# A graph network kernel: the rectified rows move from PSUM to SBUF, and two PSUM tiles stop sharing a bank

## The chip, the cores and the metric

The kernel runs on one core of a Trainium2 chip. The metric is the device time of one execution in microseconds (us), from start to end. All data is float32, indices are int32.

## The reference

Two layers of message passing over a graph with 12500 nodes of 96 features and 212500 edges sorted by destination node.

```python
# layer 0
m = relu(feat[src]) + 1e-7
ex = exp(m - seg_max[dst])
a = ex / segment_sum(ex, dst)[dst]
msg = segment_sum(a * m, dst)
x = layernorm(x + (feat + msg) @ W + b)
# layer 1, 8 heads of 12 features
q, k, v = x @ Wq + bq, x @ Wk + bk, x @ Wv + bv
s = exp(clip((k[src] * q[dst] / sqrt(12) * (edge_attr @ We + be)).sum(head), -5, 5))
h = segment_sum(v[src] * s, dst) / (segment_sum(s, dst) + 1e-6)
out = layernorm(x + h)
```

## The kernel before

The edges are cut into 1661 tiles of 128 edges (one per partition), and the tiles into 416 groups of four (`G = 4`, `NG = 416`). The nodes are cut into 98 tiles of 128 and 25 chunks of four tiles; about 17 groups of edges (`PER`) belong to a chunk, and a chunk's node work starts 4 groups (`LAG`) after its last edges. Every engine has its program written out by hand, with semaphores between the engines; nothing reorders it. An engine that waits for a semaphore holds up all that stands behind it in its own program.

Stage 1 (layer 0) runs over the 416 groups. GpSimd gathers the source rows of x with one indirect DMA per tile (`gather`, line 417): it reads the tile's 128 indices from the SBUF table `src_i` and issues the descriptors; the rows land in `xr`, a ring of 8 groups (`R0`). GpSimd may run up to 8 groups ahead (it waits for `s_relu`). ScalarE applies Relu (`relu_rows`, line 645) from `xr` into the PSUM tile `ps_relu` (banks 6 and 7, by parity of the group), and Exp with a global bias (`exp_rows`, line 652) from `ps_relu` into the first half of the SBUF tile `ex`. Its program puts the Relu of group g + 1 ahead of the Exp of group g. VectorE multiplies (`weigh_rows`, line 880): `(relu + 1e-7) * exp`, from `ps_relu` and `ex`, into the second half of `ex`. Directly behind it VectorE makes the one-hot matrix of group g + 2 (`make_onehot0`, line 773) from the SBUF tiles `iota_w` and `lane`. TensorE sums rows per destination with that matrix (`sum_rows`, line 502), and VectorE adds its PSUM result to the ring `sums0` (lines 890, 892).

Between these, each engine does the node work of the chunks (`node_stages`): `messages` on VectorE, `turn_merged` on TensorE (transposes into `ps_mt`), `copy_merged` on ScalarE (line 610), `nodes_out` on TensorE (line 463, into `ps_y`), `node_stats` and `node_norm` on VectorE (line 816 adds `ps_y` and x1 and signals `s_yx`), `root` on ScalarE (line 617, square root), then the projections to query, key and value, stored to DRAM. `ps_mt` and `ps_y` both lie in bank 2, so `turn_merged(c)` waits for `s_yx` of the chunk before.

When all tables are stored, stage 2 (layer 1) runs over the same 416 groups: GpSimd gathers rows of `key_value` into `rows` (line 417 again), and VectorE works at lines 930 (`rows` and PSUM), 936 (`weigh_values`: `rows` and `vals`, both in SBUF), 944 (`prod` and PSUM), 959, 778 (`make_onehot1`: `iota_w` and `rel`, both in SBUF) and 965.

Of the kernel before, what the change touches and what calls it, by code (L numbers as in the profile page):

```python
# [8 lines left out]
ACT = mybir.ActivationFunctionType  # L9
# [7 lines left out]
P = 128  # L17
NODES, EDGES, D, HEADS = 12500, 212500, 96, 8
# [3 lines left out]
G = 4  # L22
# [25 lines left out]
EPS_MSG, EPS_LN, EPS_Z, CLIP = 1e-7, 1e-5, 1e-6, 5.0  # L48


def tiles_of_group(g):
    return min(G, ET - g * G)


def tiles_of_chunk(c):
    return min(CT, NT - c * CT)


def last_group(c):
    return min(PER * (c + 1) + LAG, NG - 1)  # L60


def build(nc, x, src_pt, dst_pt, first, ids, edge_t, w0, wqkv, we, out):
    ctx = ExitStack()
    with ctx:  # L65
        def sb(name, shape, dt=FP32):
            return ctx.enter_context(nc.sbuf_tensor(name, shape, dt))

        def ps(name, shape, dt=FP32):
            return ctx.enter_context(nc.psum_tensor(name, shape, dt))  # L70

        def sem(name):
            return ctx.enter_context(nc.semaphore(name))
# [16 lines left out]
        halves = sb("halves", [1, NG, 2], I32)  # L90
        done_to = sb("done_to", [P, (NG // PER + 2) * PER], I32)
        ahead = sb("ahead", [P, NG])
        ex = sb("ex", [P, 2, G, 2 * D])
        onehot = sb("onehot", [P, RO, G, P])
        onehot_t = sb("onehot_t", [P, 2, 2, P])
# [31 lines left out]
        xr = rows[:, :, :, :].rearrange("p a b c -> p (a b c)")[:, 0:R0 * G * D].rearrange(  # L127
            "p (a b c) -> p a b c", b=G, c=D)
# [8 lines left out]

        banks = ps("banks", [P, 8, 512])
        ps_sum0 = [banks[:, b, 0:W0] for b in range(2)]
        ps_mt = banks[0:D, 2, :]  # L140
        ps_relu = [banks[:, 6 + b, 0:G * D].rearrange("p (a b) -> p a b", b=D) for b in range(2)]
        ps_y = banks[:, 2, 0:CT * D].rearrange("p (a b) -> p a b", b=D)
        ps_xt = banks[0:D, 3, :]
        ps_qkv = [banks[:, 4 + b, 0:3 * D] for b in range(2)]
# [23 lines left out]
        s_relu = sem("s_relu")  # L168
# [11 lines left out]
        s_mt = sem("s_mt")  # L180
        s_yx = sem("s_yx")
# [68 lines left out]
        def irregular(engine, kind):  # L250
            engine.wait_ge(s_flag, 1)
            return nc.values_load_multi_w_load_instructions(
                flag[0:1, 0:1], engines=[kind], min_val=0, max_val=1,
                skip_runtime_bounds_check_because="it is 0 or 1")[1][0]
# [184 lines left out]
        def _(pe):  # L439
# [12 lines left out]
            def turn_merged(c):  # L452
                pe.wait_ge(s_msg, c + 1)
                if c:
                    pe.wait_ge(s_yx, c)
                for u in range(tiles_of_chunk(c)):
                    last = nc.tensor.transpose(ps_mt[:, u * P:(u + 1) * P], merged[:, u, :], ident[:, :])
                last.then_inc(s_mtr, 1)

            def nodes_out(c):  # L460
                pe.wait_ge(s_mt, c + 1)
                for u in range(tiles_of_chunk(c)):
                    last = nc.tensor.matmul(ps_y[:, u, :], mt[:, u * P:(u + 1) * P], w0_sb[:, :], start=True, stop=True)  # L463
                last.then_inc(s_y, 1)
# [139 lines left out]
        def _(act):  # L604
# [29 lines left out]
            def root1(c):  # L634
                n = tiles_of_chunk(c)
                act.wait_ge(s_var1, c + 1)
                nc.scalar.activation(std[:, 0:n], inv[:, 0:n], ACT.Sqrt).then_inc(s_std1, 1)

            with act.If(1 - irregular(act, ACT_ENGINE)):
                def relu_rows(g):  # L640
                    b, r, n = g % 2, g % R0, tiles_of_group(g)
                    act.wait_ge(s_row[r], 16 * G * (g // R0) + 16 * n)
                    if g >= 2:
                        act.wait_ge(s_p, g - 1)
                    nc.scalar.activation(ps_relu[b][:, 0:n, :], xr[:, r, 0:n, :], ACT.Relu).then_inc(s_relu, 1)  # L645

                def exp_rows(g):
                    b, n = g % 2, tiles_of_group(g)
                    act.wait_ge(s_relu, g + 1)
                    if g >= 2:  # L650
                        act.wait_ge(s_sum, g - 1)
                    nc.scalar.activation(ex[:, b, 0:n, 0:D], ps_relu[b][:, 0:n, :], ACT.Exp,  # L652
                                         bias=gneg[:, :]).then_inc(s_exp, 1)

                def node_stages(at):
                    for c in range(NC):
                        if last_group(c) + 2 == at:
                            copy_merged(c)
                        if last_group(c) + 4 == at:
                            root(c)  # L660
                        if last_group(c) + 7 == at:
                            copy_turned(c)
                        if last_group(c) + 8 == at:
                            copy_projected(c)

                act.wait_ge(s_gneg, 1)
                relu_rows(0)
                for g in range(NG):
                    if g + 1 < NG:
                        relu_rows(g + 1)  # L670
                    exp_rows(g)
                    node_stages(g - 2)
                for at in range(NG - 2, NG + 9):
                    node_stages(at)

                def copy_onehot(g):
                    act.wait_ge(s_tr1, g + 1)
                    if g >= 2:
                        act.wait_ge(s_qe, g - 1)
                    nc.scalar.copy(onehot_t[:, g % 2, :, :].rearrange("p a b -> p (a b)"), ps_t).then_inc(s_oht, 1)  # L680

                def exp_scores(g):
                    b, n = g % 2, tiles_of_group(g)
                    act.wait_ge(s_clip, g + 1)
                    if g >= 2:
                        act.wait_ge(s_sum1, g - 1)
                    nc.scalar.activation(vals[:, b, 0:n, D:W1], score[:, b, 0:n, :], ACT.Exp).then_inc(s_exp1, 1)  # L687

                copy_onehot(0)
                copy_onehot(1)  # L690
                for g in range(NG):
                    if g + 2 < NG:
                        copy_onehot(g + 2)
                    exp_scores(g)
                    for c in range(NC):
                        if last_group(c) + 6 == g:
                            root1(c)
                for c in range(NC):
                    if last_group(c) + 6 >= NG:
                        root1(c)  # L700
                act.nop(nofuse=True)
# [20 lines left out]
        def _(dve):  # L722
# [7 lines left out]
            V = nc.vector  # L730
# [145 lines left out]
            with dve.If(1 - irregular(dve, DVE_ENGINE)):  # L876
                def weigh_rows(g):
                    b, n = g % 2, tiles_of_group(g)
                    dve.wait_ge(s_exp, g + 1)
                    V.scalar_tensor_tensor(out=ex[:, b, 0:n, D:2 * D], in0=ps_relu[b][:, 0:n, :], scalar=EPS_MSG,  # L880
                                           in1=ex[:, b, 0:n, 0:D], op0=ALU.add, op1=ALU.mult).then_inc(s_p, 1)

                def add_rows(g, low, high):
# [214 lines left out]
```

## Time and profile before

| what | value |
|---|---|
| time, median of 2 executions | 4247.6 us (4247.46 to 4247.74) |
| the profiled execution | 4247.74 us |
| its span, first to last instruction | 4246.2 us |
| TensorE matmul busy | 2822.1 us, 66% of the span |
| VectorE busy | 2114.3 us, 50% |
| ScalarE busy | 817.3 us, 19% |
| granted TensorE clock, mean | 0.690 of full speed |
| mean memory traffic | 89 GB/s |

The profile has the busy time of each engine, groups of equal instructions with their mean duration and the idle time ahead of them, the chain of work that ended last, and a timeline of single instructions. PE is TensorE, DVE is VectorE, ACT is ScalarE, POOL is GpSimd. "out<-in" gives the program's names; PSUM tiles all appear as `banks`. In a timeline, the first number is the start in us from the start of the span and the second is the duration; both can be compared between engines. In a row of groups the mean is in ns.

### The profile page before, as it was taken

What the parts mean: (1) busy time and instruction counts of PE and PEld (TensorE: products, weight loads), DVE (VectorE), ACT (ScalarE), POOL (GpSimd) and SP (SyncE); (2) the same over time, 40 slices, a digit from 0 to 9 for tenths busy, and PEclk for the clock granted to TensorE, in tenths of its full rate; (3) what the DMA queues carried; (4) which work ended last, traced back from release to release, by engine and by line L of the source; (5) the groups of instructions that cost most, each with busy time, mean ns of one, the idle gap of its engine ahead of it and who ended that gap; (6) DMA issues with size and microseconds to landing.
All of it is one profiled execution on the core that took longest, in us unless ns stands there. A gap on an engine that the chain in (4) does not pass through costs nothing.

```text
span 4246.2 us, 46750 instructions
## 1 busy us (share of the span) xinstructions
PE 2822.1 (66%) x13152; PEld 2512.9 (59%) x13152; DVE 2114.3 (50%) x5595; ACT 817.3 (19%) x1958; POOL 3180.6 (75%) x3330
## 2 busy tenths in 40 slices
PE   3555555555555555555577877877778787777886
PEld 2444444444444444444467777767777776767776
DVE  6444444444444444444445555555555555555555
ACT  1222222222222222222211111111111111111111
POOL 7777777777777777777577777777777777777776
PEclk8676667666666666666677677677666767776666
DMA  4222222222222222222144444444444444444443
GB/s 109 45 45 46 51 45 45 45 51 46 45 45 51 45 45 45 51 45 46 43 131 130 126 131 129 129 128 129 130 127 128 129 131 130 130 128 130 130 128 101
DMA packets 289435, 376.50 MB, mean 89 GB/s; under 512 B 153301, under 2 KB 195958, under 8 KB 289174
## 3 DMA queue, kind: packets, MB, share of 16 engines
q0 software_dynamic: 132864, 245.03, 24.2%
q1 hardware_dynamic: 156310, 128.41, 10.8%
q8 instruction: 113, 1.85, 0.2%
q14 instruction: 148, 1.21, 0.1%
HBM read 353.82 MB, written 19.32 MB: 88 GB/s over the span
## 4 chain that ended last, share of the span: by engine, by line
POOL 74%; issue 24%; PE 1%; DVE 0%; DMA 0%; ACT 0%; POOLq 0%; SPq 0%; DVEq 0%; ACTq 0%
POOL rows L417 74%; PE banks L502 1%; PE banks L480 0%; DMA rows<-key_value,src_i 0%; DMA rows<-in_x,src_i 0%; DMA key_value<-qkv 0%; DMA src_i<-in_src 0%; PE banks L565 0%; DVE outs L872 0%; DVE merged L804 0%; PE banks L471 0%; POOLq L65 0%; PE banks L463 0%; DVE bn L856 0%; ACT x1t L624 0%
## 5 line engine op out<-in xcount | busy, mean ns | idle before, releaser
L417 POOL DMA_INDIRECT rows<-key_value,src_i x1661 | 1602.3, 965 | 539.0 <-issue 505.7
L417 POOL DMA_INDIRECT rows<-in_x,src_i x1661 | 1576.9, 949 | 506.3 <-issue 505.8
L502 PE MATMUL banks<-ex,onehot 128*128 128x192 f32 x3322 | 1029.2, 480 | 884.8 <-issue 881.0
L502 PEld LDWEIGHTS banks<-ex,onehot 128*128 128x128 f32 x3322 | 863.6, 287 | 1034.3 <-issue 1030.5
L880 DVE SCALAR_TENSOR_TENSOR ex<-banks,ex 128x384 f32<-128x384 f32 x416 | 231.6, 557 | 1121.1 <-ACT ex L652 1120.1
L930 DVE TENSOR_TENSOR prod<-rows,banks 128x384 f32<-128x384 f32 x416 | 230.0, 553 | 967.6 <-DMA rows<-key_value,src_i 967.6
L534 PE MATMUL banks<-we_sb,ea 97*128 97x96 f32 x3322 | 624.8, 349 | 0.0
L534 PEld LDWEIGHTS banks<-we_sb,ea 97*128 97x128 f32 x3322 | 575.2, 260 | 0.0
L554 PE MATMUL banks<-ident,onehot 128*128 128x128 f32 x832 | 248.1, 395 | 455.7 <-DVE onehot L778 451.6
L565 PEld LDWEIGHTS banks<-onehot,vals 128*104 128x104 f32 x3322 | 536.8, 250 | 1.8 <-DVE vals L936 1.8
L565 PE MATMUL banks<-onehot,vals 128*104 128x64 f32 x3322 | 532.1, 328 | 1.1 <-DVE vals L936 1.1
L680 ACT COPY onehot_t<-banks 128x256 f32<-128x256 f32 x416 | 155.0, 373 | 1833.0 <-PE banks L554 1768.9
L545 PE MATMUL banks<-qw,onehot_t 128*128 128x192 f32 x1664 | 497.6, 438 | 4.3 <-DMA qw<-query 4.3
L645 ACT ACTIVATE banks<-rows 128x384 f32<-128x384 f32 x416 | 205.2, 493 | 1497.2 <-DMA rows<-in_x,src_i 1491.7
L554 PEld LDWEIGHTS banks<-ident,onehot 128*128 128x128 f32 x832 | 120.3, 187 | 584.8 <-DVE onehot L778 572.7
L545 PEld LDWEIGHTS banks<-qw,onehot_t 128*128 128x128 f32 x1664 | 378.0, 263 | 4.5 <-issue 4.5
L773 DVE TENSOR_TENSOR onehot<-iota_w,lane 128x512 f32<-128x512 f32 x416 | 282.8, 680 | 0.7 <-issue 0.7
L652 ACT ACTIVATE ex<-banks,gneg 128x384 f32<-128x384 f32 x416 | 234.5, 564 | 3.4 <-PE banks L502 3.1
L936 DVE TENSOR_TENSOR vals<-rows,vals 128x384 f32<-128x384 f32 x416 | 229.0, 550 | 3.9 <-ACT vals L687 3.8
L944 DVE TENSOR_TENSOR prod<-prod,banks 128x384 f32<-128x384 f32 x416 | 227.1, 546 | 0.0
L959 DVE TENSOR_REDUCE score<-prod 128x32 f32<-128x384 f32 x416 | 226.0, 543 | 0.1
L778 DVE TENSOR_TENSOR onehot<-iota_w,rel 128x256 f32<-128x256 f32 x416 | 171.8, 413 | 0.1
(98 smaller groups left out, 1410.8 us busy)
## 6 DMA issues: line engine op xcount, KB each, us to landing
ea<-in_edge_t SPq DMA_DIRECT2D x415, 192.0 KB
rows<-in_x,src_i POOLq DMA_INDIRECT x1661, 2.5
rows<-key_value,src_i POOLq DMA_INDIRECT x1661
qw<-query SPq DMA_DIRECT2D x832, 24.0 KB
key_value<-qkv SPq DMA_DIRECT2D x24, 384.0 KB, 3.3
x<-in_x SPq DMA_DIRECT2D x7, 672.0 KB, 7.4
query<-qkv SPq DMA_DIRECT2D x24, 192.0 KB, 2.4
out<-outs SPq DMA_DIRECT2D x24, 192.0 KB
```

The lines of the kernel that those rows point to most:

```text
L417: pool.indirect_dma_start(out=to[0:n, r, u, :], out_offset=None, in_=table, in_offset=bass.IndirectOffsetOnAxis(ap=src_i[0:n, g * G + u:g ...
L502: last = nc.tensor.matmul(ps_sum0[b], onehot[:, r, u, :], ex[:, b, u, :], start=u == 0, stop=u == n - 1)
L534: last = nc.tensor.matmul(ps_e[b][:, u * D:(u + 1) * D], ea[:, r, u, :], we_sb[:, :], start=True, stop=True)
L545: last = nc.tensor.matmul(ps_q[b][:, 2 * j * D:2 * (j + 1) * D], onehot_t[:, b, j, :], qw[:, r, :], start=True, stop=True)
L554: last = nc.tensor.transpose(ps_t[:, j * P:(j + 1) * P], onehot1[:, g % RO, 2 * j:2 * j + 2, :].rearrange("p a b -> p (a b)"), ident[:, :])
L565: last = nc.tensor.matmul(ps_sum1[b], vals[:, b, u, :], onehot1[:, g % RO, u, :], start=u == 0, stop=u == n - 1)
L652: nc.scalar.activation(ex[:, b, 0:n, 0:D], ps_relu[b][:, 0:n, :], ACT.Exp, bias=gneg[:, :]).then_inc(s_exp, 1)
L773: V.tensor_tensor(onehot[:, g % RO, 0:n, :], iota_w[:, :].unsqueeze(1).to_broadcast([P, n, P]), lane[:, g, 0:n].unsqueeze(2).to_broadcast( ...
L880: V.scalar_tensor_tensor(out=ex[:, b, 0:n, D:2 * D], in0=ps_relu[b][:, 0:n, :], scalar=EPS_MSG, in1=ex[:, b, 0:n, 0:D], op0=ALU.add, op1=A ...
L930: V.tensor_tensor(prod[:, b, 0:n, :], rows[:, r, 0:n, 0:D], ps_q[b][:, 0:n * D].rearrange("p (a b) -> p a b", b=D), ALU.mult).then_inc(s_p ...
L936: V.tensor_tensor(vals[:, b, 0:n, 0:D].rearrange("p a (h d) -> p a h d", d=HD), rows[:, r, 0:n, D:2 * D].rearrange("p a (h d) -> p a h d", ...
L944: V.tensor_tensor(prod[:, b, 0:n, :], prod[:, b, 0:n, :], ps_e[b][:, 0:n * D].rearrange("p (a b) -> p a b", b=D), ALU.mult).then_inc(s_pe, 1)
```

## The change

The rectified rows get an SBUF tile of their own, `relu`, with two buffers as before. Line 645 writes it, lines 652 and 880 read it. The two PSUM banks that held them are free in stage 1, and `ps_mt` moves from bank 2 to bank 6, so that it no longer shares a bank with `ps_y`. Accordingly `turn_merged(c)` waits until the copy of the chunk before has been made (`s_mt`), and `nodes_out(c)` waits until `ps_y` of the chunk before has been read (`s_yx`).

```diff
--- before.py
+++ after.py
@@ -90,6 +90,7 @@
         halves = sb("halves", [1, NG, 2], I32)
         done_to = sb("done_to", [P, (NG // PER + 2) * PER], I32)
         ahead = sb("ahead", [P, NG])
+        relu = sb("relu", [P, 2, G, D])
         ex = sb("ex", [P, 2, G, 2 * D])
         onehot = sb("onehot", [P, RO, G, P])
         onehot_t = sb("onehot_t", [P, 2, 2, P])
@@ -137,8 +138,7 @@
 
         banks = ps("banks", [P, 8, 512])
         ps_sum0 = [banks[:, b, 0:W0] for b in range(2)]
-        ps_mt = banks[0:D, 2, :]
-        ps_relu = [banks[:, 6 + b, 0:G * D].rearrange("p (a b) -> p a b", b=D) for b in range(2)]
+        ps_mt = banks[0:D, 6, :]
         ps_y = banks[:, 2, 0:CT * D].rearrange("p (a b) -> p a b", b=D)
         ps_xt = banks[0:D, 3, :]
         ps_qkv = [banks[:, 4 + b, 0:3 * D] for b in range(2)]
@@ -452,13 +452,15 @@
             def turn_merged(c):
                 pe.wait_ge(s_msg, c + 1)
                 if c:
-                    pe.wait_ge(s_yx, c)
+                    pe.wait_ge(s_mt, c)
                 for u in range(tiles_of_chunk(c)):
                     last = nc.tensor.transpose(ps_mt[:, u * P:(u + 1) * P], merged[:, u, :], ident[:, :])
                 last.then_inc(s_mtr, 1)
 
             def nodes_out(c):
                 pe.wait_ge(s_mt, c + 1)
+                if c:
+                    pe.wait_ge(s_yx, c)
                 for u in range(tiles_of_chunk(c)):
                     last = nc.tensor.matmul(ps_y[:, u, :], mt[:, u * P:(u + 1) * P], w0_sb[:, :], start=True, stop=True)
                 last.then_inc(s_y, 1)
@@ -642,14 +644,14 @@
                     act.wait_ge(s_row[r], 16 * G * (g // R0) + 16 * n)
                     if g >= 2:
                         act.wait_ge(s_p, g - 1)
-                    nc.scalar.activation(ps_relu[b][:, 0:n, :], xr[:, r, 0:n, :], ACT.Relu).then_inc(s_relu, 1)
+                    nc.scalar.activation(relu[:, b, 0:n, :], xr[:, r, 0:n, :], ACT.Relu).then_inc(s_relu, 1)
 
                 def exp_rows(g):
                     b, n = g % 2, tiles_of_group(g)
                     act.wait_ge(s_relu, g + 1)
                     if g >= 2:
                         act.wait_ge(s_sum, g - 1)
-                    nc.scalar.activation(ex[:, b, 0:n, 0:D], ps_relu[b][:, 0:n, :], ACT.Exp,
+                    nc.scalar.activation(ex[:, b, 0:n, 0:D], relu[:, b, 0:n, :], ACT.Exp,
                                          bias=gneg[:, :]).then_inc(s_exp, 1)
 
                 def node_stages(at):
@@ -877,7 +879,7 @@
                 def weigh_rows(g):
                     b, n = g % 2, tiles_of_group(g)
                     dve.wait_ge(s_exp, g + 1)
-                    V.scalar_tensor_tensor(out=ex[:, b, 0:n, D:2 * D], in0=ps_relu[b][:, 0:n, :], scalar=EPS_MSG,
+                    V.scalar_tensor_tensor(out=ex[:, b, 0:n, D:2 * D], in0=relu[:, b, 0:n, :], scalar=EPS_MSG,
                                            in1=ex[:, b, 0:n, 0:D], op0=ALU.add, op1=ALU.mult).then_inc(s_p, 1)
 
                 def add_rows(g, low, high):
```

## Rows read from the trace of the kernel before

**Rows 1.** The page: GpSimd's busy us, share of the span, instructions.

```profile
PE 2822.1 (66%) x13152; PEld 2512.9 (59%) x13152; DVE 2114.3 (50%) x5595; ACT 817.3 (19%) x1958; POOL 3180.6 (75%) x3330
```

**Rows 2.** The page: shares of the chain that ended last, by engine.

```profile
POOL 74%; issue 24%; PE 1%; DVE 0%; DMA 0%; ACT 0%; POOLq 0%; SPq 0%; DVEq 0%; ACTq 0%
```

**Rows 3.** Groups on GpSimd: line, xcount, busy us, mean ns, idle before, releasers.

```profile
L417 POOL DMA_INDIRECT rows<-key_value,src_i x1661 | 1602.3, 965 | 539.0 <-issue 505.7 <-DMA key_value<-qkv 33.2
L417 POOL DMA_INDIRECT rows<-in_x,src_i x1661 | 1576.9, 949 | 506.3 <-issue 505.8 <-DMA src_i<-in_src 0.6
```

**Rows 4.** Timeline of catch-up: start us, us, engine, line, xcount, idle before.

```profile
46.69 0.94 POOL L417 DMA_INDIRECT rows<-in_x,src_i  x1 [0.30 <-issue]
46.70 0.71 DVE L773 TENSOR_TENSOR onehot<-iota_w,lane 128x512 f32<-128x512 f32 x1
...
50.36 0.68 DVE L773 TENSOR_TENSOR onehot<-iota_w,lane 128x512 f32<-128x512 f32 x1
50.43 1.43 POOL L417 DMA_INDIRECT rows<-in_x,src_i  x1 [0.30 <-issue]
```

**Rows 5.** Timeline of stage 2, GpSimd and VectorE.

```profile
2902.90 0.55 DVE L936 TENSOR_TENSOR vals<-rows,vals 128x384 f32<-128x384 f32 x1
2903.04 1.23 POOL L417 DMA_INDIRECT rows<-key_value,src_i  x1 [0.30 <-issue]
...
2904.43 0.41 DVE L778 TENSOR_TENSOR onehot<-iota_w,rel 128x256 f32<-128x256 f32 x1
2904.57 1.08 POOL L417 DMA_INDIRECT rows<-key_value,src_i  x1 [0.30 <-issue]
```

**Rows 6.** Timeline of stage 1: groups at its start and end.

```profile
39.92 0.56 DVE L880 SCALAR_TENSOR_TENSOR ex<-banks,ex 128x384 f32<-128x384 f32 x1 [0.91 <-ACT ex L652]
40.13 0.94 POOL L417 DMA_INDIRECT rows<-in_x,src_i  x1 [0.30 <-issue]
...
59.70 0.49 ACT L645 ACTIVATE banks<-rows 128x384 f32<-128x384 f32 x1 [4.02 <-DMA rows<-in_x,src_i]
60.13 0.56 ACT L652 ACTIVATE ex<-banks,gneg 128x384 f32<-128x384 f32 x1
60.72 0.56 DVE L880 SCALAR_TENSOR_TENSOR ex<-banks,ex 128x384 f32<-128x384 f32 x1 [3.22 <-ACT ex L652]
60.91 0.94 POOL L417 DMA_INDIRECT rows<-in_x,src_i  x1 [0.30 <-issue]
61.20 0.68 DVE L773 TENSOR_TENSOR onehot<-iota_w,lane 128x512 f32<-128x512 f32 x1
...
2061.90 0.56 DVE L880 SCALAR_TENSOR_TENSOR ex<-banks,ex 128x384 f32<-128x384 f32 x1 [3.27 <-ACT ex L652]
2062.08 0.94 POOL L417 DMA_INDIRECT rows<-in_x,src_i  x1 [0.30 <-issue]
...
2081.81 0.56 DVE L880 SCALAR_TENSOR_TENSOR ex<-banks,ex 128x384 f32<-128x384 f32 x1 [3.17 <-ACT ex L652]
2082.05 0.94 POOL L417 DMA_INDIRECT rows<-in_x,src_i  x1 [0.30 <-issue]
```

**Rows 7.** Timeline of the handover between the stages.

```profile
2102.75 0.63 PE L457 MATMUL banks<-ident,merged 128*96 128x128 f32 x2 [3.10 <-DVE ys L816]
...
2104.24 0.20 ACT L617 ACTIVATE std<-inv 128x4 f32<-128x4 f32 x1 [4.67 <-DVE inv L828]
2104.35 0.35 ACT L610 COPY mt<-banks 96x256 f32<-96x256 f32 x1
...
2118.63 0.96 POOL L417 DMA_INDIRECT rows<-key_value,src_i  x1 [33.22 <-DMA key_value<-qkv]
```

**Rows 8.** Groups on ScalarE, shapes apart.

```profile
L652 ACT ACTIVATE ex<-banks,gneg 128x384 f32<-128x384 f32 x415 | 234.2, 564 | 1.2 <-PE banks L502 0.9
L645 ACT ACTIVATE banks<-rows 128x384 f32<-128x384 f32 x415 | 205.0, 494 | 1496.5 <-DMA rows<-in_x,src_i 1491.7 <-DVE ex L880 4.7
L680 ACT COPY onehot_t<-banks 128x256 f32<-128x256 f32 x416 | 155.0, 373 | 1833.0 <-PE banks L554 1768.9 <-issue 64.1
L687 ACT ACTIVATE vals<-score 128x32 f32<-128x32 f32 x415 | 96.5, 232 | 4.7 <-DVE score L965 4.4
...
L645 ACT ACTIVATE banks<-rows 128x96 f32<-128x96 f32 x1 | 0.3, 254 | 0.7 <-DVE ex L880 0.7
```

**Rows 9.** Groups on VectorE, shapes apart.

```profile
L773 DVE TENSOR_TENSOR onehot<-iota_w,lane 128x512 f32<-128x512 f32 x415 | 282.5, 681 | 0.7 <-issue 0.7
L880 DVE SCALAR_TENSOR_TENSOR ex<-banks,ex 128x384 f32<-128x384 f32 x415 | 231.3, 557 | 1121.0 <-ACT ex L652 1120.1
```

## The prediction

> **What bounds the kernel.** I read the page's busy shares first [rows 1]: GpSimd has the largest, 75%, ahead of TensorE with 66% and VectorE with 50%. A share doesn't say who sets the end, so the chain that ended last comes next [rows 2]: 74% of it is GpSimd (all of it line 417, the indirect gather), and 24% is "issue", the gap ahead of the next gather. The grouped GpSimd rows [rows 3] say the same per instruction: 1661 gathers in each stage, 949 and 965 ns each, and of the idle time ahead of them nearly all is issue (506 / 1661 = 0.30 us each). Only 33 us are a wait, once, between the stages. So one gather costs 0.94 + 0.30 = 1.25 us, a group of four 5.0 us, and stage 1 runs from gather to gather until about 2085 us. ScalarE waits 1492 us for gathered rows, VectorE 1120 us for ScalarE [rows 8, 9]. That is 3.6 and 2.7 us of slack per group: making their work a little longer or shorter is free by itself. The question is only whether the edit makes **a gather** longer.
>
> **What lengthens a gather.** Most take 0.94 or 0.95 us. The exceptions stand beside VectorE instructions whose two inputs both lie in SBUF. Catch-up at the start [rows 4]: the one-hot (iota_w, lane: both SBUF, 512 elements) starts at 50.36, a gather at 50.43 takes 1.43 us and ends 1.50 after the one-hot's start. Stage 2 [rows 5]: L936 (rows, vals: both SBUF, 384 elements per partition) starts at 2902.90, the gather at 2903.04 takes 1.23 and ends 1.37 after that start; L778 (both SBUF, 256 elements) starts at 2904.43, the gather at 2904.57 takes 1.08 and ends 1.22 after. 1.50, 1.37, 1.22 to 1.23 for 512, 384, 256 elements: the end moves by about 1.04 ns per element, about the pace of VectorE itself (681 against 557 ns for 128 elements more, [rows 9]). So, just after its start, a gather reads its indices from SBUF, and that read waits until VectorE has streamed its inputs. For 384 elements: a gather that starts d after the VectorE instruction ends at 1.37, so it is late by 1.37 - 0.944 - d = 0.426 - d.
>
> The other side of the race: gather at 46.69, one-hot at 46.70 [rows 4]. The gather takes 0.94, the one-hot 0.71 for its usual 0.68: whoever reads first wins, and VectorE then loses only 0.03 to 0.04. So the border lies between d = -0.01 (this pair) and d = 0.07 (the pair at 50.36); I take 0.04.
>
> With **one** PSUM input nothing happens. In [rows 6] the scalar_tensor_tensor of line 880 starts at 60.72, a gather at 60.91 inside it takes 0.94; near the end of the stage, 2061.90 and 2062.08: 0.94 again.
>
> **The change, part by part.** (1) `relu` moves to SBUF, so line 880's inputs are `relu` and `ex`, both SBUF, 384 elements: by operands it becomes L936's kind. All depends on d, and d isn't random, since the start of line 880 hangs on the landing of a gather: relu 0.49, exp 0.56, then line 880, 1.02 us after the relu started [rows 6]. d is 0.19 and 0.18 in these two groups. Of the 416 groups 357 (the first at 39.92 with d = 0.21, the last at 2081.81 with 0.24) have a gather starting 0.04 to 0.43 us after line 880; their mean d is 0.202. In the 59 others line 880 is off its usual phase, in the catch-up and where node work holds an engine. At unchanged phase: 357 x (0.426 - 0.202) = 80 us.
>
> (2) The phase moves, since ScalarE's operations change place. From [rows 8]: relu 494 ns at 384 elements, 254 at 96, so 0.83 ns per element and 174 fixed (SBUF to PSUM). A copy PSUM to SBUF has 373 - 213 = 160 fixed; an exp SBUF to SBUF 232 - 27 = 205. Reading SBUF for PSUM is therefore dearer by about 45 ns, writing SBUF for PSUM by about 30. I expect the exp at 0.61 for 0.56 and the relu at 0.52 for 0.49. They overlap (the exp starts 0.43 after the relu), so I take the exp's 0.045 in full and the relu's 0.03 as the outer bound. Line 880 starts that much later against the gathers, d falls to about 0.16, the lateness grows to 0.26 on average, and a dozen groups fall below the border (counted as before, each line 880 placed 0.045 later): 345 x 0.26 = 90 us. With 0.075, counted in the same way: 95. With no shift: 80. With a shift of 0.04 the other way (ScalarE faster): 68. Moving the border from 0.04 down to 0 adds 3 to 6. The Trainium skill (VectorE: DVE Perf Modes, "The TRN2 errata") gives ScalarE 52 cycles more for an SBUF source than for a PSUM one; an estimate from it is 43 ns, and the trace's 45 agrees. By that page alone the sum would be the same 90.
>
> (3) The one-hot of line 773 follows line 880 by 0.48 us [rows 6], also with two SBUF inputs. A waiting gather should get in between: line 880 lets go 0.43 after its start plus the gather's own read offset, the one-hot takes hold 0.48 after plus nearly the same offset (border about 0.05 later), some 0.05 to 0.11 us of gap, and the gather has waited longest. Price if so: 0 to 0.04 on the one-hot, on an engine with 1120 us of waiting. If not, see the rivals.
>
> (4) `ps_mt` gets bank 6, `turn_merged` waits for the copy instead of the addition, `nodes_out` for the addition. The old wait shows once, 3.1 us, at 2102.75 [rows 7]. It is on the way to the 33 us handover, but its result, the second mt copy, is queued on ScalarE behind the square root: that ran at 2104.24, the copy at 2104.35. TensorE could turn up to 3.1 us earlier and the copy would still start at 2104.35. Gain 0, at most that 3.1 us if the order were different. The new wait in `nodes_out(24)` is for the same addition, done by 2102.75, while its other wait, for the mt copy, lasts past 2104.35: 0. In the stage itself the addition was 17 groups earlier: 0. The handover gets at most 0.1 to 0.3 us from longer relu and exp.
>
> (5) Stage 2 has none of these lines: 0. Line 880 itself takes 557 ns with one PSUM input [rows 9], L936 with two SBUF inputs and the same 384 elements 0.55 [rows 5]: 0, and hidden.
>
> Sum: +90 us on the profiled 4246.2 us span, which is 1.4 us under that execution's 4247.7; the median shown is 4247.6. Forecast 4247.6 + 90 = 4338.
>
> **Rivals.** *No stall (ends not slower).* No row shows a scalar_tensor_tensor with two SBUF inputs; if it fetches `relu` and `ex` without taking what the gather's read needs, part (1) is 0, ScalarE's shift is hidden, and the time is 4248. For it: line 880 with `ex` in SBUF never stalls a gather now. Against: it has one SBUF input now, and all three lines with two (773, 936, 778) do stall one. It decides at the first undisturbed group: gathers within line 880 stay 0.94. The Trainium skill (SBUF — State Buffer, "Who interferes with whom") infers that such VectorE instructions don't hold descriptor generation, since that needs the write interface; by that this rival holds, while the same section says that two SBUF inputs contend with a GpSimd instruction that reads SBUF. The 1.23 and 1.08 us of [rows 5] side with the second.
>
> *No gap.* The waiting gather doesn't get in ahead of the one-hot. It then waits until 0.48 + 0.556 = 1.036 after line 880 (1.50 - 0.944 = 0.556 is the hold for 512 elements): 357 x (1.036 - 0.202) = 298 us, 4546. Against it: the gap in (3) and the short loss at 46.70. No row shows a gather waiting through two such instructions in a row.
>
> *The phase slips out.* If ScalarE's chain becomes later by 0.18 instead of 0.045, most gathers read first: about 50 us by the same count; by 0.25, 5 us. The middle, 30 us, gives 4278. The fixed parts in [rows 8] lie within 0.09 of each other (160 to 244), which speaks against it.
>
> **Numbers.** Mechanism as forecast 0.80, no stall 0.08, no gap 0.07, slipped phase 0.05. The main case spans 68 to 105 us by the bounds of (2), with something for d's own spread: 4300 to 4370. That holds its 0.80. A change of 2%, about what a measurement of this kernel can tell from none, is 85 us, so the forecast of 90 lies just beyond: of the main case I give 0.55 to over 85 us (any shift of 0.03 or more), 0.25 to less. Slower by over 2%: 0.55 + 0.07 = 0.62; within 2%: 0.25 + 0.08 + 0.03 = 0.36; faster 0.02, for which I know no mechanism.
>
> **What would show it.** Gathers from in_x: mean 949 goes to about 949 + 90000 / 1661 = 1003 ns, in three short ones and one of 1.15 to 1.25 us; those from key_value stay at 965. Issue stays 0.30 each. A late gather ends 1.37 us after line 880's start. Exp near 0.61 and relu near 0.52 us. The first stage-2 gather comes near 2209 instead of 2118.6, and the rest of the kernel lasts the same. Wrong would be: stalls of 1.8 us (no gap), all at 0.94 (no stall), or d near 0 with one-hots or line 880 at 0.03 more (slipped phase).

## The result and the profile after

| | before | after |
|---|---|---|
| median of 2 executions | 4247.6 us | 4349.7 us (4349.58 to 4349.85) |
| ratio to before, 95% interval | 1 | 1.0235 (1.0219 to 1.0252) |
| profiled execution | 4247.74 us | 4346.85 us |
| its span | 4246.2 us | 4345.4 us |

The change makes the kernel slower by 102 us in the medians and by 99 us between the two profiled executions; the profiled one of after is 3 us below the two that the median is taken from (all executions of the kernel after on record lie between 4343.5 and 4353.9), and what follows accounts for the 99. Busy time of the engines and the chain that ended last, from the page of the kernel after, against [rows 1, 2]:

```profile
PE 2864.4 (66%) x13152; PEld 2540.4 (58%) x13152; DVE 2149.3 (49%) x5595; ACT 832.6 (19%) x1958; POOL 3281.0 (76%) x3330
...
POOL 75%; issue 23%; PE 0%; DVE 0%; DMA 0%; ACT 0%; POOLq 0%; SPq 0%; DVEq 0%; ACTq 0%
```

TensorE, VectorE and ScalarE are busy for 42, 35 and 15 us more than before, but as before they make up next to nothing of the chain. (VectorE's single instructions add up to 2436 us before and 2437 after; their records only overlap less.) GpSimd makes up three quarters of it and is busy for 3281.0 us, 100.4 more. The groups on GpSimd in the kernel after, against [rows 3]:

```profile
L417 POOL DMA_INDIRECT rows<-in_x,src_i x1661 | 1677.6, 1010 | 506.4 <-issue 505.7 <-DMA src_i<-in_src 0.7
L417 POOL DMA_INDIRECT rows<-key_value,src_i x1661 | 1602.0, 964 | 538.8 <-issue 505.6 <-DMA key_value<-qkv 33.0 <-DVE vals L938 0.3
```

Nothing was added to GpSimd, and each gather in stage 1 takes 1010 ns for 949: 1677.6 - 1576.9 = 100.7 us. Stage 2 (1602.0 for 1602.3) and the issue gaps (505.7 for 505.8) are as before, and so is the one wait between the stages:

```profile
2219.18 0.96 POOL L417 DMA_INDIRECT rows<-key_value,src_i  x1 [32.97 <-DMA key_value<-qkv]
```

That is the first gather of stage 2 in the timeline, at 2219.2 us for 2118.6 [rows 7]. So the whole 100 us arises before it. One group early in stage 1, from the timeline of the kernel after, against the group at 59.70 of [rows 6]:

```profile
59.76 0.52 ACT L647 ACTIVATE relu<-rows 128x384 f32<-128x384 f32 x1 [4.23 <-DMA rows<-in_x,src_i]
60.19 0.60 ACT L654 ACTIVATE ex<-relu,gneg 128x384 f32<-128x384 f32 x1
60.82 0.56 DVE L882 SCALAR_TENSOR_TENSOR ex<-relu,ex 128x384 f32<-128x384 f32 x1 [3.35 <-ACT ex L654]
60.98 1.21 POOL L417 DMA_INDIRECT rows<-in_x,src_i  x1 [0.30 <-issue]
61.30 0.68 DVE L775 TENSOR_TENSOR onehot<-iota_w,lane 128x512 f32<-128x512 f32 x1
...
62.50 0.94 POOL L417 DMA_INDIRECT rows<-in_x,src_i  x1 [0.30 <-issue]
```

L882 is the weighing (880 before), now with both inputs in SBUF. The gather that starts 0.16 us after it takes 1.21 for 0.94 us and ends 60.98 + 1.21 - 60.82 = 1.37 after the weighing's start, as a gather beside L936 did in [rows 5]. The one-hot of line 775 starts at 61.30, long before that gather's end. Had the gather waited for it too, it would have ended 1.50 after the one-hot's start [rows 4], at 62.80; it ended at 62.19. So it slipped in between the two. The gather after it, at 62.50, takes 0.94.

ScalarE's groups, against [rows 8]:

```profile
L654 ACT ACTIVATE ex<-relu,gneg 128x384 f32<-128x384 f32 x415 | 248.7, 599 | 1.7 <-PE banks L504 1.4
L647 ACT ACTIVATE relu<-rows 128x384 f32<-128x384 f32 x415 | 216.7, 522 | 1575.5 <-DMA rows<-in_x,src_i 1570.6 <-DVE ex L882 4.8
```

Exp takes 599 for 564 ns, Relu 522 for 494. From the start of the relu to the start of the weighing it is 1.06 us for 1.02, and the distance d from the start of the weighing to that of the gather shrinks from 0.202 to 0.172 us on average.

Adding up the single gathers of stage 1 in the trace that take more than 0.96 us, by the VectorE instruction they meet: in the kernel after 348 meet the weighing, with 90.0 us of lateness (0.259 each), and 23 meet the clearing of a chunk's slots, with 12.3 us (21 of them late by 0.49 on average, two by 1.0 to 1.1). Before, one stood beside the weighing (0.5 us; it ends when a gather held by the one-hot behind the weighing would) and none was late behind a clearing. Gathers behind the one-hot or the two-input additions of `messages` cost 4.1 us before and 3.1 after. The sum, 90.0 - 0.5 + 12.3 - 1.0 = 100.8, is the measured 100.7.

The border at d = 0.04 came out as well: the 20 gathers that start from 0.03 ahead of the start of a weighing to 0.042 behind it, away from the clearings, all take 0.94, and from 0.047 on they are late.

The 23 are what the prediction did not have. One of them, from the timeline of the kernel after:

```profile
140.97 0.70 DVE L811 MEMSET sums<- 128x768 f32 x1
141.45 1.44 POOL L417 DMA_INDIRECT rows<-in_x,src_i  x1 [0.30 <-issue]
141.59 0.49 DVE L882 SCALAR_TENSOR_TENSOR ex<-relu,ex 128x384 f32<-128x384 f32 x1
```

L811 is the memset of `messages`. The gather at 141.45 starts 0.14 us *ahead* of the weighing's record and by the border should have gone first, but takes 1.44. It ends 1.30 after the start of the weighing, whose record begins before the memset's ends (at 141.67) and is 0.07 shorter than usual. This holds for the weighing behind each of the 24 clearings that it follows in the kernel after (it starts 0.08 us ahead of the memset's end, with 0.49). In the kernel before, with one operand in PSUM, it starts 0.03 us behind the memset's end and takes its usual 0.56. Below, a weighing with such a short record that begins within the memset's is called a short one.

### The profile page after: what moved, and what is told of

Read it like the earlier page. It is cut to its first block, busy times and chain, and to the rows that moved or that the text cites. A ratio compares the mean times of both kernels' runs of the same rounds, so it can differ in the third digit from the quotient of the medians.

```text
span 4345.4 us, 46774 instructions
## 1 busy us (share of the span) xinstructions
PE 2864.4 (66%) x13152; PEld 2540.4 (58%) x13152; DVE 2149.3 (49%) x5595; ACT 832.6 (19%) x1958; POOL 3281.0 (76%) x3330
## 3 DMA queue, kind: packets, MB, share of 16 engines
q14 instruction: 148, 1.21, 0.1%
## 4 chain that ended last, share of the span: by engine, by line
POOL 75%; issue 23%; PE 0%; DVE 0%; DMA 0%; ACT 0%; POOLq 0%; SPq 0%; DVEq 0%; ACTq 0%
POOL rows L417 75%; PE banks L504 0%; DMA rows<-key_value,src_i 0%; PE banks L482 0%; DMA rows<-in_x,src_i 0%; DMA key_value<-qkv 0%; DMA src_i<-in_src 0%; DVE outs L874 0%; DVE vals L938 0%; DVE merged L806 0%; PE banks L473 0%; POOLq L65 0%; PE banks L465 0%; DVE prod L932 0%; DVE bn L858 0%
## 5 line engine op out<-in xcount | busy, mean ns | idle before, releaser
L417 POOL DMA_INDIRECT rows<-in_x,src_i x1661 | 1677.6, 1010 | 506.4 <-issue 505.7
L417 POOL DMA_INDIRECT rows<-key_value,src_i x1661 | 1602.0, 964 | 538.8 <-issue 505.6
L882 DVE SCALAR_TENSOR_TENSOR ex<-relu,ex 128x384 f32<-128x384 f32 x416 | 231.4, 556 | 1175.2 <-ACT ex L654 1175.0
L536 PE MATMUL banks<-we_sb,ea 97*128 97x96 f32 x3322 | 642.9, 357 | 0.0
L536 PEld LDWEIGHTS banks<-we_sb,ea 97*128 97x128 f32 x3322 | 593.1, 267 | 0.0
L647 ACT ACTIVATE relu<-rows 128x384 f32<-128x384 f32 x416 | 217.0, 522 | 1576.1 <-DMA rows<-in_x,src_i 1570.6
L547 PE MATMUL banks<-qw,onehot_t 128*128 128x192 f32 x1664 | 507.5, 445 | 4.1 <-DMA qw<-query 4.1
L654 ACT ACTIVATE ex<-relu,gneg 128x384 f32<-128x384 f32 x416 | 249.1, 599 | 2.7 <-PE banks L504 2.4
```

Source lines behind the costliest of these rows:

```text
L417: pool.indirect_dma_start(out=to[0:n, r, u, :], out_offset=None, in_=table, in_offset=bass.IndirectOffsetOnAxis(ap=src_i[0:n, g * G + u:g ...
L536: last = nc.tensor.matmul(ps_e[b][:, u * D:(u + 1) * D], ea[:, r, u, :], we_sb[:, :], start=True, stop=True)
L547: last = nc.tensor.matmul(ps_q[b][:, 2 * j * D:2 * (j + 1) * D], onehot_t[:, b, j, :], qw[:, r, :], start=True, stop=True)
L654: nc.scalar.activation(ex[:, b, 0:n, 0:D], relu[:, b, 0:n, :], ACT.Exp, bias=gneg[:, :]).then_inc(s_exp, 1)
L882: V.scalar_tensor_tensor(out=ex[:, b, 0:n, D:2 * D], in0=relu[:, b, 0:n, :], scalar=EPS_MSG, in1=ex[:, b, 0:n, 0:D], op0=ALU.add, op1=ALU. ...
```

## The experiments

Each ratio is against executions of the kernel before that were made beside the run. Times in the text are medians.

### Which part of the change costs the time

**Only the bank and the waits undone.**

```diff
-        ps_mt = banks[0:D, 6, :]
+        ps_mt = banks[0:D, 2, :]
 # turn_merged(c)
-                    pe.wait_ge(s_mt, c)
+                    pe.wait_ge(s_yx, c)
 # nodes_out(c)
-                if c:
-                    pe.wait_ge(s_yx, c)
```

> The changed kernel with only its second part undone: ps_mt back in bank 2 and the old waits; relu stays in SBUF. Theory (a gather waits while VectorE streams two SBUF inputs): the second part is worth nothing, 4350 us, mean gather of stage 1 1010 ns. Rival (the shared bank and the moved waits cost the time): back near 4248 us, gathers at 949 ns. A part of each would lie between.

Measured: 4348.8 us, ratio 1.0239 (1.0222 to 1.0256), the same as the kernel after. Its gathers of stage 1 take 1010 ns too, 1677.5 us in all. The second part of the change is worth nothing that can be measured. The trace of the kernel after shows why the one old wait of 3.1 us [rows 7] gave nothing back:

```profile
2202.40 0.43 PE L457 MATMUL banks<-ident,merged 128*96 128x128 f32 x2 [1.89 <-DVE merged L810]
...
2204.98 0.20 ACT L619 ACTIVATE std<-inv 128x4 f32<-128x4 f32 x1 [4.67 <-DVE inv L830]
2205.09 0.35 ACT L612 COPY mt<-banks 96x256 f32<-96x256 f32 x1
```

TensorE now turns the last chunk at 2202.40, ahead of the addition of line 818 (at 2202.79). But the copy of its result stands behind the square root in ScalarE's program, and runs directly after it, as it did before (2104.24 and 2104.35).

**VectorE reads PSUM, ScalarE as in the kernel after.** A third ScalarE operation copies the rectified rows to PSUM, in banks 6 and 7 (the bank and the waits are the old ones). Shown against the kernel after:

```diff
+                def copy_relu(g):
+                    b, n = g % 2, tiles_of_group(g)
+                    act.wait_ge(s_relu, g + 1)
+                    nc.scalar.copy(ps_relu[b][:, 0:n, :], relu[:, b, 0:n, :]).then_inc(s_cp, 1)
                     exp_rows(g)
+                    if g + 1 < NG:
+                        copy_relu(g + 1)
 # weigh_rows(g)
+                    dve.wait_ge(s_cp, g + 1)
                     dve.wait_ge(s_exp, g + 1)
-                    V.scalar_tensor_tensor(out=ex[:, b, 0:n, D:2 * D], in0=relu[:, b, 0:n, :], scalar=EPS_MSG,
+                    V.scalar_tensor_tensor(out=ex[:, b, 0:n, D:2 * D], in0=ps_relu[b][:, 0:n, :], scalar=EPS_MSG,
```

> Relu goes to SBUF and Exp reads it there, as in the changed kernel, but ScalarE then also copies the rectified rows to PSUM (behind the Exp, so the Exp's start keeps its phase), and VectorE's weighing reads that copy. Only VectorE's first input differs from the changed kernel; ScalarE works more, not less. Theory: no gather waits for the weighing, 4248 to 4255 us, stage 1 gathers near 950 ns, Relu 522 and Exp 599 ns as in the changed kernel. Rival (ScalarE's slower SBUF operations or the longer chain cost the time): 4350 us or more.

Measured: 4251.9 us, ratio 1.0007 (0.9998 to 1.0017): no change from before. The gathers of stage 1 and one group in the timeline:

```profile
L419 POOL DMA_INDIRECT rows<-in_x,src_i x1661 | 1581.2, 952 | 506.5 <-issue 505.8 <-DMA src_i<-in_src 0.7
```

```profile
1168.24 0.60 ACT L659 ACTIVATE ex<-relu,gneg 128x384 f32<-128x384 f32 x1
1168.74 0.47 ACT L652 COPY banks<-relu 128x384 f32<-128x384 f32 x1
1168.94 0.56 DVE L891 SCALAR_TENSOR_TENSOR ex<-banks,ex 128x384 f32<-128x384 f32 x1 [3.20 <-ACT ex L659]
...
1169.17 0.94 POOL L419 DMA_INDIRECT rows<-in_x,src_i  x1 [0.30 <-issue]
```

Relu and Exp take what they take in the kernel after, ScalarE has 469 ns more to do per group, and VectorE does the same on the same values. What matters to the gathers is the place of one operand. The gather that starts 0.23 us into the weighing takes 0.94. That is not the phase: the weighing starts 0.07 us later here, and still 307 gathers start 0.04 to 0.43 us after its start, and none of them is late. In the kernel after it is 348 of 350. So neither ScalarE's slower operations nor its longer chain cost time: the weighing's first operand in SBUF does.

**The mirror: ScalarE as before, VectorE reads SBUF.** Relu and Exp stay on PSUM; the copy goes to SBUF. Shown against the kernel before:

```diff
+                    nc.scalar.copy(relu[:, b, 0:n, :], ps_relu[b][:, 0:n, :]).then_inc(s_cp, 1)
 # weigh_rows(g)
+                    dve.wait_ge(s_cp, g + 1)
                     dve.wait_ge(s_exp, g + 1)
-                    V.scalar_tensor_tensor(out=ex[:, b, 0:n, D:2 * D], in0=ps_relu[b][:, 0:n, :], scalar=EPS_MSG,
+                    V.scalar_tensor_tensor(out=ex[:, b, 0:n, D:2 * D], in0=relu[:, b, 0:n, :], scalar=EPS_MSG,
```

> The mirror of the run before: Relu to PSUM and Exp from PSUM, as in the kernel before, and a copy in SBUF that only VectorE's weighing reads. ScalarE's Relu and Exp stay at 494 and 564 ns. Theory: the gathers wait at the phase of the kernel before, 357 x (0.43 - 0.20) = 80 us, so 4325 to 4340 us, stage 1 gathers near 998 ns, ends 1.37 after the weighing's start. Rival (ScalarE's slower operations): 4248 us. The gap to 4350 is what the phase shift and the first group after a chunk's clearing are worth.

Measured: 4358.0 us, ratio 1.0259 (1.0242 to 1.0276). The rival (ScalarE's slower operations) is out, but the expected time was missed by 18 us at its upper end, and the kernel is slower than the one after, although its Exp is faster. The mean gather of stage 1 takes 1016 ns. A group:

```profile
1253.18 0.49 ACT L647 ACTIVATE banks<-rows 128x384 f32<-128x384 f32 x1 [3.98 <-DMA rows<-in_x,src_i]
1253.61 0.56 ACT L659 ACTIVATE ex<-banks,gneg 128x384 f32<-128x384 f32 x1
...
1254.27 0.56 DVE L891 SCALAR_TENSOR_TENSOR ex<-relu,ex 128x384 f32<-128x384 f32 x1 [3.44 <-ACT ex L659]
1254.35 1.30 POOL L419 DMA_INDIRECT rows<-in_x,src_i  x1 [0.30 <-issue]
```

From the relu's start to the weighing it is 1.09 us, more than the 1.06 of the kernel after, and d is 0.08 in this group. This run and the one before it have a second semaphore wait on VectorE ahead of the weighing. In both, the weighing starts 0.10 us after the Exp's end (medians), for 0.03 in the kernels with one wait. So I take the 0.07 us to be the price of that wait, though no run took it away alone. A later weighing is a smaller d and a longer wait: the 345 gathers here are late by 0.296 us each, 102.2 us in all. The expectation was written for an unchanged phase, 80 us. It also left out the 23 gathers behind the clearings, which are late by 11.7 us here too.

### Who comes first

**A pause on ScalarE.** In the kernel after, a dead copy between Relu and Exp:

```diff
+                    nc.scalar.copy(pause[:, g % 4, :], zeros[:, 0:240])
                     act.wait_ge(s_relu, g + 1)
```

> The changed kernel with a dead copy of 240 elements on ScalarE between the Relu of group g + 1 and the Exp of group g. The weighing starts about 0.31 us later against the gathers, so the distance d goes from 0.16 to about -0.15 and the gather reads its indices first. Theory: added work makes it faster, 4250 to 4275 us; the weighing itself may take 0.60 for 0.56 where the two meet. Rival (the time goes by how much ScalarE and VectorE have to do, or by a share of a common bandwidth, not by who comes first): 4350 us or more.

Measured: 4274.2 us, ratio 1.0062 (1.0045 to 1.0078), as expected. Added dead work makes the kernel after 75 us faster. Two groups of its timeline, a usual one and one behind a chunk's clearing (L813):

```profile
1250.49 0.94 POOL L418 DMA_INDIRECT rows<-in_x,src_i  x1 [0.30 <-issue]
1250.64 0.56 DVE L884 SCALAR_TENSOR_TENSOR ex<-relu,ex 128x384 f32<-128x384 f32 x1 [3.11 <-ACT ex L656]
...
1256.73 2.02 POOL L418 DMA_INDIRECT rows<-in_x,src_i  x1 [0.30 <-issue]
1256.83 0.70 DVE L813 MEMSET sums<- 128x768 f32 x1
1257.44 0.49 DVE L884 SCALAR_TENSOR_TENSOR ex<-relu,ex 128x384 f32<-128x384 f32 x1
```

The gather at 1250.49 starts 0.15 us ahead of the weighing of line 884 and takes 0.94; of the gathers of stage 1 only 88 take over 0.96 us, for 387. Most of the 25 us that are left are the second pattern: the gather at 1256.73 takes 2.02 us. It starts 0.10 ahead of the memset and waits through the memset and the weighing, a short one, and again ends 1.31 after the weighing's start. There are 20 of about 2 us and two of 1.4, late by 21.8 us in all.

**The weighing in two halves.**

```diff
+                    for lo, hi in ((0, 2), (2, n)) if n > 2 else ((0, n),):
+                        last = V.scalar_tensor_tensor(out=ex[:, b, lo:hi, D:2 * D], in0=relu[:, b, lo:hi, :],
+                                                      scalar=EPS_MSG, in1=ex[:, b, lo:hi, 0:D], op0=ALU.add,
+                                                      op1=ALU.mult)
+                    last.then_inc(s_p, 1)
```

> The changed kernel with the weighing cut in two instructions of 192 elements, so the same two SBUF inputs and the same elements. Theory (a gather waits until the instruction that is streaming has read its inputs, 0.43 us for 384 elements, so 0.23 for 192, and slips in between two instructions): with the distances of the changed kernel (most between 0.10 and 0.25 us) a gather is late by 0.07 us on average for 0.26, so about 20 us, plus about 10 us in the groups after a chunk's clearing: 4270 to 4295 us. If a waiting gather can't slip in between two such instructions that follow each other: 4345 us or more.

Measured: 4283.3 us, ratio 1.0084 (1.0069 to 1.01), as expected. The mean gather of stage 1 takes 973 ns. A group (the two halves are merged in one row):

```profile
1253.62 0.63 DVE L883 SCALAR_TENSOR_TENSOR ex<-relu,ex 128x192 f32<-128x192 f32 x2 [3.06 <-ACT ex L654]
1253.80 0.99 POOL L417 DMA_INDIRECT rows<-in_x,src_i  x1 [0.30 <-issue]
1254.16 0.69 DVE L775 TENSOR_TENSOR onehot<-iota_w,lane 128x512 f32<-128x512 f32 x1
```

The gather at 1253.80 ends 1.17 after the first half's start, for 1.37 with the whole: 0.20 earlier for 192 elements fewer, as [rows 4, 5] had it. So it did not wait for the second half. One more VectorE instruction per group, with the same elements from the same places, takes 66 us off the kernel after. This also shows that the gap between two such instructions is wide enough for a waiting gather. Of the lateness that is left, 21.7 us stand behind the halves; 18.8 us are 23 gathers that start 0.04 us ahead of a clearing and wait through it and the first half (1.77 us each), where the expectation had 10.

### The stall behind a chunk's clearing

**Something small between the clearing and the weighing.** In the kernel after:

```diff
                 V.memset(slots(c, n), 0.0).then_inc(s_zero, 1)
+                V.tensor_copy(tiny[:, c:c + 1], ps_misc[:, 2 * P:2 * P + 1])
```

> The changed kernel with a one-element copy from PSUM between the memset that clears a chunk's slots and the weighing that follows it, 25 times in all. Theory B (a two-input instruction directly behind the memset takes hold early): the 21 gathers of 1.43 us, once per chunk, fall back to about 0.94, worth 10 us: 4338 to 4342 us. Theory C (the memset itself holds the gather up): the stalls stay, 4349 us.

Measured: 4338.4 us, ratio 1.0217 (1.0203 to 1.0231). The intervals of the ratios of this run and of the kernel after overlap, so by them the time alone does not settle it, though all five executions (4335.9 to 4342.9) lie below all of the kernel after. The median is what theory B gave. The trace settles it:

```profile
L418 POOL DMA_INDIRECT rows<-in_x,src_i x1661 | 1667.8, 1004 | 506.5 <-issue 505.7 <-DMA src_i<-in_src 0.7
```

```profile
228.52 0.70 DVE L812 MEMSET sums<- 128x768 f32 x1
229.01 0.94 POOL L418 DMA_INDIRECT rows<-in_x,src_i  x1 [0.30 <-issue]
229.25 0.16 DVE L813 COPY tiny<-banks 128x1 f32<-128x1 f32 x1
229.32 0.55 DVE L884 SCALAR_TENSOR_TENSOR ex<-relu,ex 128x384 f32<-128x384 f32 x1
```

The gather at 229.01 stands 0.49 us after the start of the memset (L812), as the one at 141.45 did, and takes 0.94. None of the late gathers behind a clearing is left, which is 12.3 us less; the one-hot's share rises from 3.1 to 6.7 us. The sum of stage 1's gathers falls from 1677.6 to 1667.8 us. The memset alone doesn't hold a gather; it takes the weighing directly behind it.

**A dead memset ahead of every weighing**, of 300 elements:

```diff
                     dve.wait_ge(s_exp, g + 1)
+                    V.memset(pause[:, g % 4, :], 0.0)
```

> The changed kernel with a dead memset of 300 elements on VectorE directly ahead of the weighing: the weighing starts about 0.3 us later, as in the run with the pause on ScalarE, but it now stands directly behind a memset instead of behind a wait. Theory A (only the weighing's own start counts): gathers read first, 4260 to 4280 us as with the pause on ScalarE. Theory B (a two-input weighing queued directly behind a memset takes hold before its own start, so that a gather waits through both; so read from the stalls of 0.49 and 1.08 us once per chunk): a stall in nearly every group of 0.5 to 0.7 us, 4420 to 4550 us.

Measured: 4288.4 us, ratio 1.0097 (1.0082 to 1.0113). Theory B, in the form that any memset will do, has fallen, and theory A's number was missed by 8 us. A group:

```profile
1254.25 0.31 DVE L883 MEMSET pause<- 128x300 f32 x1 [2.80 <-ACT ex L655]
1254.32 0.94 POOL L418 DMA_INDIRECT rows<-in_x,src_i  x1 [0.30 <-issue]
1254.57 0.56 DVE L884 SCALAR_TENSOR_TENSOR ex<-relu,ex 128x384 f32<-128x384 f32 x1
1255.05 0.68 DVE L776 TENSOR_TENSOR onehot<-iota_w,lane 128x512 f32<-128x512 f32 x1
...
1255.56 0.99 POOL L418 DMA_INDIRECT rows<-in_x,src_i  x1 [0.30 <-issue]
```

The gather at 1254.32 starts 0.07 us into the memset (L883), with the weighing behind it, and takes 0.94. So do most. But 65 groups have a late gather and a short weighing, 21.7 us in all, and 22 of these gathers start around the memset's start and wait through both, 1.44 to 1.56 us (two that start 0.10 and 0.13 us ahead of such a memset take 0.94). What A's number lacked stands in the last two rows: the one-hot starts 0.3 us later too, and now catches the next gather (0.99). Gathers that meet the one-hot are late by 20.8 us in all, for 3.1 in the kernel after.

**The same with 768 elements**, the size of the clearing:

> As the run with the dead memset ahead of the weighing, but with 768 elements for 300, the size of the clearing after which gathers of 1.43 us and more stood once per chunk. The weighing starts about 0.62 us after the memset, which starts where the weighing started; the gather starts some 0.16 us into the memset. Theory D (a gather that starts while a long memset streams waits on through the weighing queued directly behind it): in most groups a gather ends 1.92 us after the memset's start and is late by 0.8 us, 4247 + 0.8 x 350 = about 4530 us. Theory A (only the weighing's own start counts): the gathers in the memset take 0.94 us, the next one stands at 1.41, 0.8 us after the weighing's start, and is late by 0.1 us behind the one-hot, if at all: 4250 to 4310 us.

Measured: 4369.2 us, ratio 1.0297 (1.028 to 1.0314). Neither number was met. Three groups, the first while VectorE had a backlog:

```profile
701.30 1.95 POOL L418 DMA_INDIRECT rows<-in_x,src_i  x1 [0.30 <-issue]
701.33 0.70 DVE L883 MEMSET pause<- 128x768 f32 x1
701.95 0.49 DVE L884 SCALAR_TENSOR_TENSOR ex<-relu,ex 128x384 f32<-128x384 f32 x1
...
708.54 0.94 POOL L418 DMA_INDIRECT rows<-in_x,src_i  x1 [0.30 <-issue]
708.73 0.70 DVE L883 MEMSET pause<- 128x768 f32 x1 [5.07 <-ACT ex L655]
709.44 0.56 DVE L884 SCALAR_TENSOR_TENSOR ex<-relu,ex 128x384 f32<-128x384 f32 x1
```

```profile
713.57 0.68 DVE L776 TENSOR_TENSOR onehot<-iota_w,lane 128x512 f32<-128x512 f32 x1
713.62 1.45 POOL L418 DMA_INDIRECT rows<-in_x,src_i  x1 [0.30 <-issue]
```

At 708.54 a gather starts 0.19 us ahead of the memset and takes 0.94, and most gathers around the start of a dead memset take 0.94: theory D is wrong for them. At 701.30 one takes 1.95. What differs is the weighing's record. After the memset at 708.73 the weighing starts behind the memset's end, at 709.44, with 0.56. After the one at 701.33 it is a short one: its record begins at 701.95, within the memset's, and has 0.49. The same stands at 141.59 in the kernel after and at 1257.44 in the run with the pause on ScalarE. Over the whole run, 279 gathers start around or in a memset with a full weighing behind it, and none takes more than 0.95; 31 start so ahead of a short one, and all are late, 17 of them by about 1 us.

So a gather waits through both where the weighing's record begins in the memset's tail. Why it begins there in 72 groups and not in the 344 others, the runs don't settle. A short wait of VectorE ahead of the memset goes with it (0.1 to 1.1 us for the 72, 0.2 to 5.2 for the others), but draws no clean border.

Most of the time above the kernel before has a simpler cause, the last rows: a gather starts 0.05 us after the one-hot (L776), and takes 1.45. Gathers that meet the one-hot are late by 86.6 us in all, those that meet the weighing by 37.9. The pause has moved the next conflict in the chain onto a gather; theory A's number had the weighing 0.62 after the memset, where it is 0.71 in most groups.

### The same rule used on the kernel before

```diff
+                    if g + 2 < NG:
+                        make_onehot1(g + 2)
                     if g < NG:
                         head_sums(g)
-                    if g + 2 < NG:
-                        make_onehot1(g + 2)
```

> The kernel before with one edit in stage 2: the one-hot of group g + 2 (two SBUF inputs, 256 elements) stands ahead of the head sums, 0.47 us earlier against the gathers. Shifting all its starts in the trace of before by -0.47 takes the gathers' lateness behind it from 16.8 to 2.5 us. Theory: 4233 to 4236 us, mean gather of stage 2 956 for 965 ns, stage 1 unchanged. Rival (VectorE's order is hidden work and does not matter): no difference.

Measured: 4239.4 us beside 4247.0 for the kernel before, ratio 0.9983 (0.9974 to 0.9992): faster than both kernels, by little. The groups on GpSimd:

```profile
L417 POOL DMA_INDIRECT rows<-key_value,src_i x1661 | 1593.2, 959 | 537.2 <-issue 505.5 <-DMA key_value<-qkv 31.4 <-DVE vals L936 0.3
L417 POOL DMA_INDIRECT rows<-in_x,src_i x1661 | 1576.6, 949 | 506.3 <-issue 505.4 <-DMA src_i<-in_src 0.6 <-ACT banks L645 0.3
```

Stage 2's gathers take 959 for 965 ns, 1593.2 for 1602.3 us; stage 1 is unchanged. The gain of 9 us in the gathers' sum is the lateness behind the one-hot: 149 gathers late by 16.2 us before, 30 by 6.8 here. The expected 12 to 15 us in the time, from a rest of 2.5 us behind the one-hot, was too much; the median gained 8. Part of what is left stands on the wrong side of the border: 6 of the 30 gathers start 0.02 to 0.07 us ahead of the one-hot and are late all the same. One of them:

```profile
2326.69 0.21 DVE L954 TENSOR_TENSOR sums<-sums,banks 104x64 f32 x1
2326.75 1.31 POOL L417 DMA_INDIRECT rows<-key_value,src_i  x1 [0.30 <-issue]
2326.82 0.42 DVE L778 TENSOR_TENSOR onehot<-iota_w,rel 128x256 f32<-128x256 f32 x1
```

It starts 0.07 ahead of the one-hot (L778) and ends 1.24 after its start. Here too the two-input instruction's record begins within that of a short one ahead of it, an addition this time. So the border of 0.04 does not hold behind every instruction.

## Why the prediction was right, and where it was not

- **What bounds the kernel** held: 100.7 us more in GpSimd's gathers of stage 1, 99 us more in the span.
- **The lateness rule** (a gather ends 1.37 after a two-input instruction of 384 elements) held, at 1.375 for 348 gathers. The run with VectorE on PSUM shows that it is the operand, and the halves show that the wait goes by the number of elements. The picture behind the rule is argued, not shown: that it is the index read which waits, and that VectorE lets go when its inputs are streamed and not at its end. The traces show only when a gather ends. The Trainium skill (SBUF — State Buffer, "Who interferes with whom") says that a VectorE instruction with two SBUF inputs contends with a GpSimd instruction that reads SBUF; the 1010 ns for 949 agree. The same section infers that descriptor generation is not held up by such an instruction, and the rival *no stall* rested on that. Here the gathers are held all the same, 348 of them; which part of a gather waits, no run separates.
- **The phase** (part 2) held: Exp 0.60 (forecast 0.61), Relu 0.52, the weighing 0.04 later, 348 gathers late by 0.259 us for 345 by 0.26. That term was 90 us, and the trace has 90.0. To this closeness it is luck: d fell to 0.172 and not to 0.16, and the rule's constant was 0.431 for 0.426.
- **The gap** (part 3) held: no gather waits for the one-hot as well, and the halves show it again.
- **The bank and the waits** (part 4), 0: held, by the run that undid them and by the two rows of the handover.
- **What was missing** is a term in the sum: part (1) put the 59 groups in which line 880 is off its usual phase at nothing, without pricing them. In 23 of them the weighing stands directly behind a chunk's clearing and makes a gather late by 0.5 us: 12.3 us. The trace of before could not show it, because there the instruction behind the memset had one SBUF input and its record started behind the memset's end. With it the sum is 102 and the forecast 4350, for 4349.7 measured. That these agree within 1 us is luck again, as executions of this kernel differ by some 10 us.
- The claim in the part on lateness that "whoever reads first wins" holds by the start times where the weighing's record does not begin within another's. Behind the clearings it fails: the gather started 0.14 us ahead of the weighing's record and lost.

The rivals *no stall*, *no gap* and *slipped phase* did not happen; the pause on ScalarE made the third happen, and took 75 us off the kernel after.

## What to carry to other kernels

Where GpSimd's indirect DMAs set the pace, count the SBUF inputs of every VectorE instruction that can run beside them: a second one makes it a competitor, and leaving an operand in PSUM, where a bank is free, keeps it out. The price of a conflict falls with the distance between the two starts (0.43 us less d for 384 elements here), so it is read from the timeline, and shorter instructions, another order or even a pause can remove it. Any such shift must be followed through to the next two-input instruction, which may land on the next gather.

## What was not expected of the hardware

- A two-input VectorE instruction whose record begins within the preceding memset's holds a gather that started up to 0.14 us ahead of the memset: up to 2.06 us for 0.94 (the pause on ScalarE), and 1.44 for one that started during it (the kernel after). A memset followed by a one-element copy, or by a weighing that starts after its end, held none (0.94 to 0.95).
- One additional semaphore wait ahead of a VectorE instruction went along with a start 0.07 us later after the Exp's end. In the mirror run, with its faster Relu and Exp, the weighing was 0.03 us later in all than in the kernel after, and its gathers were late by 12 us more.
- Dead work of 0.37 us per group on ScalarE made the kernel after faster by 75 us, and cutting a VectorE instruction in two by 66 us.
